# Weight preparation spread over the last attention tiles, layer norm roots moved to GpSimd

**Profile.** How to read it: one execution, slowest core, us unless ns; L and a number is a source line. 1 busy time by engine, 2 the same in 40 slices (tenths; PEclk the granted TensorE clock), 3 DMA queues, 4 the chain that set the end, 5 groups by cost and what they waited for, 6 DMA issues and landing times. The chain is left out here.

```text
span 1077.6 us, 19805 instructions
## 1 busy us (share of the span) xinstructions
PE 853.2 (79%) x6111; PEld 503.1 (47%) x6132; DVE 813.5 (75%) x1512; ACT 657.8 (61%) x1209; POOL 414.8 (38%) x378
## 2 busy tenths in 40 slices
PE   0379999999999985688898779499999997267585
PEld 0235445454455542345555544367666675123242
DVE  5757777778777887378788654748888888869886
ACT  4147777878787664466665255666555557278670
POOL 4455757575666210154445210143333330000056
PEclk9959999999999996699999979589898998589867
DMA  9435343434343300000000020000000000000012
GB/s 319 111 92 128 85 97 78 101 81 95 86 87 90 77 2 1 1 1 1 1 0 1 1 88 6 2 1 1 2 1 0 0 1 1 1 0 1 1 59 97
DMA packets 103493, 48.41 MB, mean 45 GB/s; under 512 B 75384, under 2 KB 98552, under 8 KB 103432
## 3 DMA queue, kind: packets, MB, share of 16 engines
q1 hardware_dynamic: 37384, 43.46, 13.7%
q10 hardware_dynamic: 66048, 4.20, 3.9%
HBM read 34.26 MB, written 12.58 MB: 43 GB/s over the span
## 5 line engine op out<-in xcount | busy, mean ns | idle before, releaser
L571 ACT ACTIVATE probs<-ps_exp,tile_scale 128x512 f32<-128x512 f32 x320 | 210.9, 679 | 86.8 <-PE ps_exp L646 81.6
L386 DVE TENSOR_REDUCE rowmax<-ps_max 128x2 f32<-128x256 f32 (+3 forms) x256 | 201.9, 811 | 29.6 <-PE ps_max L628 28.6
L627 PE MATMUL ps_max<-ks,qs 66*128 66x384 f16 (+3 forms) x512 | 132.9, 315 | 46.8 <-DMA qs<-zeros 26.8
L645 PE MATMUL ps_exp<-qs,ks 66*128 66x384 f16 (+3 forms) x512 | 136.7, 310 | 16.2 <-ACT probs L571 15.7
L1092 POOL TENSOR_TENSOR square<-relu 128x512 f32<-128x512 f32 x64 | 77.3, 1210 | 107.0 <-ACT relu L1060 102.6
L1612 ACT ACTIVATE gate_sb<-c_g,a_t 128x128 f32<-128x128 f32 x256 | 72.8, 368 | 62.3 <-PE c_g L1806 62.0
L628 PE MATMUL ps_max<-mask_qk,ident 128*128 128x128 bf16 x512 | 105.4, 228 | 0.0
L646 PE MATMUL ps_exp<-mask_kq,ident 128*128 128x128 bf16 x512 | 98.6, 224 | 0.0
L645 PEld LDWEIGHTS ps_exp<-qs,ks 66*128 66x128 f16 x512 | 50.9, 99 | 100.1 <-issue 41.4
L659 PE MATMUL ps_out<-probs,vs 128*32 128x512 f32 (+3 forms) x1024 | 92.3, 456 | 2.6 <-issue 1.5
L1796 PE MATMUL c_s<-q_diag,c_xT 128*128 128x512 f32 x128 | 76.3, 680 | 18.3 <-DVE pair L1654 14.2
(11 more groups left out here) (350 smaller groups left out, 1976.0 us busy)
## 6 DMA issues: line engine op xcount, KB each, us to landing
scratch<-parts SPq DMA_DIRECT2D x128, 64.0 KB, 2.5
qs<-scratch SPq DMA_DIRECT2D x64, 128.0 KB
ks<-scratch SPq DMA_DIRECT2D x64, 128.0 KB
c_sb<-in_ctx SPq DMA_DIRECT2D x8, 512.0 KB, 8.8
x_sb<-in_x SPq DMA_DIRECT2D x8, 512.0 KB, 8.8
vs<-in_ctx ACTq DMA_DIRECT2D x32, 128.0 KB, 3.3
out<-x_sb SPq DMA_DIRECT2D x8, 512.0 KB, 2.9
qs<-maxparts SPq DMA_DIRECT2D x64, 4.0 KB, 1.7
```

The costliest lines, as they stand in the source:

```text
L386: nc.vector.tensor_reduce(rowmax[:, t.slot2, :].rearrange("p (g i) -> p g i", i=QB)[:, 2 * h:2 * h + 2, i], ps_max[n % 2][:, :, 0:P * (i + ...
L571: nc.scalar.activation(probs[:, prob_slot(t, e), :], ps_exp[e % 2][:], ACT.Exp, scale=tile_scale[:, t.slot:t.slot + 1]).then_inc(exp_done, 1)
L627: nc.tensor.matmul(o, qs[:, t.slot, g, P * i:P * (i + 1)], ks[:, t.slot, g, 0:P * (i + 1)], start=True, stop=False)
L645: nc.tensor.matmul(o, ks[:, t.slot, g, P * j:P * (j + 1)], qs[:, t.slot, g, P * j:POS], start=True, stop=False)
```

**Timings so far.**

| what | value |
|---|---|
| time, median of 3 | 1075.35 us (1071.76 to 1078.94) |
| the profiled execution's own time | 1079.3 us |
| its span, mean granted TensorE clock | 1077.6 us, 0.896 |
| busy: PE, DVE, ACT, POOL | 853.2, 813.5, 657.8, 414.8 us |
| attention in steady state, 260 to 290 us: PE, DVE, ACT busy | 27.51, 23.19, 23.65 of 30 us |
| end of attention, 400 to 420 us: PE, DVE, ACT busy | 13.37, 18.08, 10.45 of 20 us |
| start of the ternary layer, 420 to 440 us: PE, DVE, ACT busy; granted clock | 9.59, 5.78, 7.44 of 20 us; 0.50 |

**Reference program.**

```python
def _layernorm(x, axis=-1, eps=1e-05):
    m = jnp.mean(x, axis=axis, keepdims=True)
    v = jnp.var(x, axis=axis, keepdims=True)
    return (x - m) / jnp.sqrt(v + eps)

def _bitlinear(x, w_latent):                      # first feed-forward layer
    scale = clip(mean(abs(w_latent), axis=1), 1e-05)
    tern = clip(round(w_latent / scale), -1.0, 1.0)
    return x @ (tern * scale).T

h = _bitlinear(x, w_fc) + gate * (x @ v.T @ fast_b.T @ u.T)
y = _bitlinear(relu(h) ** 2, w_proj)

x = x + xattn0(layernorm(x), ctx, ctx)            # causal softmax attention with rotary positions
x = x + ffn0(layernorm(x))                        # the ternary layer above; w_fc (1024, 256), w_proj (256, 1024)
x = x + xattn1(layernorm(x), ctx, ctx)            # gated linear attention (mLSTM), 8 heads
x = x + ffn1(layernorm(x))                        # int8 feed-forward layer, 704 wide
```

**Patch.**

- The square root on ScalarE, the epsilon inside it and the reciprocal on VectorE become one GpSimd `pow` with exponent -0.5; VectorE adds the epsilon itself. There are still 11 VectorE operations.
- The roots of the ternary layer and of the gates are taken in two turns: the first 28 tiles before the block ends (ahead of the last tile's own output), the last 4 tiles at the start of the next block. So there are eight turns in place of six, with 4, 28, 28, 4, 28, 4, 24 and 8 tiles.
- The preparation of the ternary layer's weights on VectorE is cut into pieces that run between the maxima of tiles 24 to 31; the transposes and stores of the first 13 groups run inside tiles 30 and 31, in a new order.
- The rounding passes change: the pass in place over f32 with two operations and a second to bf16 become a pass f32 to bf16 and a pass bf16 to bf16. The low-rank part is split with fewer passes.

```diff
-def layer_norm_scales(nc, dve, m, sqrt_turn, lo=0, hi=TILES):
+def layer_norm_scales(nc, dve, m, turn, lo=0, hi=TILES):
...
 
-    dve.wait_ge(m.ln_sqrt, sqrt_turn)
-    c.link(nc.vector.reciprocal(rstd, lnw[:, 5, :]))
-
-    c.link(nc.vector.scalar_tensor_tensor(lnw[:, 0, :], lnw[:, 4, :], LN_EPS, rstd, ALU.add, ALU.mult))
-    c.link(nc.vector.tensor_tensor(lnw[:, 2, :], lnw[:, 0, :], rstd, ALU.mult))
+    c.link(nc.vector.tensor_scalar(lnw[:, 4, :], lnw[:, 4, :], LN_EPS, None, ALU.add))
+
+    dve.wait_ge(m.ln_rooted, turn)
+    c.link(nc.vector.tensor_tensor(lnw[:, 0, :], lnw[:, 4, :], lnw[:, 5, :], ALU.mult))
+    c.link(nc.vector.tensor_tensor(lnw[:, 2, :], lnw[:, 0, :], lnw[:, 5, :], ALU.mult))
     c.link(nc.vector.tensor_scalar(lnw[:, 3, :], lnw[:, 2, :], -0.5, 1.5, ALU.mult, ALU.add))
-    c.link(nc.vector.tensor_tensor(rstd, rstd, lnw[:, 3, :], ALU.mult))
+    c.link(nc.vector.tensor_tensor(rstd, lnw[:, 5, :], lnw[:, 3, :], ALU.mult))
     c.link(nc.vector.scalar_tensor_tensor(nmr, lnw[:, 1, :], -0.5, rstd, ALU.mult, ALU.mult))
...
-LN_VAR = 5
-
-
-def layer_norm_roots(nc, act, m, turn, lo=0, hi=TILES):
-
-    act.wait_ge(m.ln_steps, LN_STEPS * (turn - 1) + LN_VAR)
-    nc.scalar.activation(m.lnw[:, 5, lo:hi], m.lnw[:, 4, lo:hi], ACT.Sqrt, bias=m.eps_t[:]).then_inc(m.ln_sqrt, 1)
+LATE = TILES - TB
+LN_VAR = 6
+
+
+def layer_norm_roots(nc, pool, m, turn, lo=0, hi=TILES):
+
+    pool.wait_ge(m.ln_steps, LN_STEPS * (turn - 1) + LN_VAR)
+    nc.gpsimd.tensor_tensor(m.lnw[:, 5, lo:hi], m.lnw[:, 4, lo:hi], m.power[:, lo:hi], ALU.pow).then_inc(m.ln_rooted, 1)
...
+            def prepare_weights(t, n):
+
+                if t == TILES - 8 and n in (1, 2, 3, NM):
+                    at = (1, 2, 3, NM).index(n)
+                    wts.row_sums(weights, 0, 2 * at, 2 * at + 2)
+                if t in (TILES - 7, TILES - 6) and n == 2:
+                    wts.row_sums(weights, 1, t - (TILES - 7), t - (TILES - 7) + 1)
+                if t in (TILES - 7, TILES - 6) and n == NM:
+                    wts.row_scales(weights, t - (TILES - 7))
+                if t == TILES - 5 and n == 1:
+                    wts.rank_parts(weights)
+                if t == TILES - 5 and n == 3:
+                    wts.v_scale(weights)
+                if t == TILES - 4 and n == 1:
+                    dve.wait_ge(rot_steps, ROT_STEPS * TILES)
+                    wts.v_square(weights)
+                if t == TILES - 4 and n == 3:
+                    wts.v_parts(weights)
+                if t == TILES - 4 and n == NM:
+                    wts.picks(weights)
+                if t == TILES - 3 and n in (1, 2):
+                    wts.magic(weights, 0, 4 * n - 4, 4 * n)
+                if t == TILES - 3 and n == 3:
+                    wts.last_parts(weights)
+                if t == TILES - 3 and n == NM:
+                    wts.magic(weights, 1, 0, DC)
+                if t == TILES - 2 and n == 1:
+                    dve.wait_ge(turned_ready, TILES)
+                    dve.wait_ge(hi_ready, TILES)
+                    dve.wait_ge(lo_ready, TILES)
+                    wts.ternary(weights, 0)
+                if t == TILES - 2 and n == NM:
+                    wts.ternary(weights, 1)
+                if t == TILES - 1 and n == 1:
+                    wts.low_parts(weights)
+                if t == TILES - 1 and n == NM:
+                    wts.hidden_bound(weights)
+                if t == TILES and n == 0:
+                    dve.wait_ge(att_steps, ATT_STEPS * LATE)
+                    layer_norm_scales(nc, dve, m, 3, 0, LATE)
...
 
-                if isinstance(t.it, int) and t.n == TILES - 3:
-                    wts.row_scales(weights, 0)
-                    wts.row_scales(weights, 1)
-                if isinstance(t.it, int) and t.n == TILES - 2:
-                    wts.small_parts(weights)
-                if isinstance(t.it, int) and t.n == TILES - 1:
-
-                    dve.wait_ge(turned_ready, TILES)
-                    dve.wait_ge(hi_ready, TILES)
-                    dve.wait_ge(lo_ready, TILES)
-                    dve.wait_ge(rot_steps, ROT_STEPS * TILES)
-                    wts.ternary(weights, 0)
-                    wts.ternary(weights, 1)
-                    wts.low_parts(weights)
 
             steps(dve, step, TILES, RB, AHEAD, 1)
-            dve.wait_ge(att_steps, ATT_STEPS * TILES)
-            layer_norm_scales(nc, dve, m, 3)
-            wts.hidden_bound(weights)
...
@@ -506,15 +533,20 @@
                                         ALU.add).then_inc(att_steps, 1)
 
             def step(t):
+                if isinstance(t.it, int) and t.n == TILES:
+                    layer_norm_roots(nc, pool, m, 3, 0, LATE)
                 if POOL_OUT == 0 and t.plus(-1).inside():
                     add_out(t.plus(-1))
                 if t.plus(5).inside():
                     low_part(t.plus(5))
                 if POOL_OUT == 1 and t.plus(-1).inside():
                     add_out(t.plus(-1))
+                if isinstance(t.it, int) and t.n == SCALES_STEP:
+                    layer_norm_roots(nc, pool, m, 2, TB, TILES)
                 if t.plus(6).inside():
                     rotate(t.plus(6))
 
+            layer_norm_roots(nc, pool, m, 1, 0, TB)
             pool.wait_ge(rope_loaded, 16)
             steps(pool, step, TILES, RB, AHEAD, 1)
...
-            nc.scalar.activation(warm[:], eps_t[:], ACT.Sqrt).then_inc(warmed, 1)
+            nc.scalar.activation(warm[:], wts.ones[:, 0:1], ACT.Exp).then_inc(warmed, 1)
             rows = ks[4 * AD:4 * AD + 2].rearrange("p r g n -> p (r g n)")
             nc.scalar.activation(rows, wts.ones[4 * AD:4 * AD + 2, 0:1].broadcast_to([2, RB * TH * POS]), ACT.Copy).then_inc(keys_padded, 1)
-            layer_norm_roots(nc, act, m, 1, 0, TB)
-
             act.wait_ge(ln_steps, LN_STEPS)
             act.wait_ge(key_steps, KEY_STEPS[0])
             act.wait_ge(padded, PADS)
@@ -575,7 +605,6 @@
                 for e in range(NE):
                     if isinstance(t.it, int) and t.n == SCALES_STEP and e == PREPARE:
 
-                        layer_norm_roots(nc, act, m, 2, TB, TILES)
                         act.wait_ge(ln_steps, 2 * LN_STEPS)
                         act.wait_ge(key_steps, KEY_STEPS[1])
...
-                    if isinstance(t.it, int) and t.n == TILES - 1 and e == WEIGHTS_AT:
+                    if isinstance(t.it, int) and t.n == TILES - 2 and e == LOW_AT:
                         for written in scr_written:
                             act.wait_ge(written, 16 * TH * TILES // 2)
                         wts.turns.scalar(act, 0, wts.LOW)
+                    if isinstance(t.it, int) and t.n == TILES - 1 and e == SMALL_AT:
+                        wts.turns.scalar(act, wts.LOW, wts.SMALL)
+                    if isinstance(t.it, int) and t.n == TILES - 1 and e == FC_AT:
+                        wts.turns.scalar(act, wts.SMALL, wts.BOUND)
 
             steps(act, step, TILES, RB, AHEAD, 1)
-            wts.turns.scalar(act, wts.LOW, wts.LOW + 4)
-            layer_norm_roots(nc, act, m, 3)
-            wts.turns.scalar(act, wts.LOW + 4)
+            wts.turns.scalar(act, wts.BOUND)
...
-                    if isinstance(t.it, int) and t.n == TILES - 1 and e == WEIGHTS_AT:
+                    if isinstance(t.it, int) and t.n == TILES - 2 and e == LOW_AT:
                         pe.wait_ge(max_done, NM * TILES)
                         wts.turns.tensor(pe, 0, wts.LOW)
+                    if isinstance(t.it, int) and t.n == TILES - 1 and e == SMALL_AT:
+                        wts.turns.tensor(pe, wts.LOW, wts.SMALL)
+                    if isinstance(t.it, int) and t.n == TILES - 1 and e == FC_AT:
+                        wts.turns.tensor(pe, wts.SMALL, wts.BOUND)
             steps(pe, step, TILES, RB, AHEAD, 1)
-            wts.turns.tensor(pe, wts.LOW)
+            wts.turns.tensor(pe, wts.BOUND)
 
 
 def rope_tables():
...
+    def row_sums(self, c, which, lo, hi):
+
+        nc, raw, size = self.nc, (self.fc_raw, self.pj_raw)[which], self.sizes[which]
+        if lo == 0:
+            c.eng.wait_ge(self.loaded[("fc", "pj")[which]], 16)
+        c.mark(nc.vector.tensor_reduce(size[:, 0, lo:hi], raw[:, lo:hi, :], AX.X, ALU.add, apply_absolute_value=True))
+
     def row_scales(self, c, which):
 
         nc, raw, size = self.nc, (self.fc_raw, self.pj_raw)[which], self.sizes[which]
-        c.eng.wait_ge(self.loaded[("fc", "pj")[which]], 16)
-        c.link(nc.vector.tensor_reduce(size[:, 0, :], raw[:], AX.X, ALU.add, apply_absolute_value=True))
+        c.sync()
         c.link(nc.vector.tensor_scalar(size[:, 1, :], size[:, 0, :], 1.0 / raw.shape[2], 1e-5, ALU.mult, ALU.max))
         self.ready["scales", which] = c.link(nc.vector.reciprocal(size[:, 2, :], size[:, 1, :]))
 
+    def magic(self, c, which, lo, hi):
+
+        nc, raw, size = self.nc, (self.fc_raw, self.pj_raw)[which], self.sizes[which]
+        for b in range(lo, hi):
```

(116 more changed lines are left out.)

**Predicted.** The prediction took VectorE to bound attention's end and GpSimd's root to decide the outcome: -11 + 6 + 5 + 5 + 3 + 1 + 1 = +10 us, +5 with pieces hidden, so 1080 us, range 1062 to 1091 us.

**Effect.** Change in run time: +1.1%.

The kernel after takes 1086.22 us (median of 8, 1083.23 to 1088.28), the kernel before 1075.66 us in the same comparison (median of 8, 1071.67 to 1078.94). The ratio is 1.0106, with a 95% interval of 1.0081 to 1.0131: slower by 10.6 us. The profiled execution of after took 1083.23 us, at the lower end of its runs, that of before 1079.3 us, just above the highest of its eight runs, so the two spans are only 3.9 us apart (1081.5 against 1077.6 us). What follows goes by the lengths of stretches, not by the spans.

The account below looks back on a forecast made before the run.

Parts of the forecast that it names:

- pieces of this hidden: Whole kernel: parts of the summed +10 us loss run hidden beside other work, leaving +5 us.
- The cost of a root: GpSimd's power at 28 columns: time goes mostly by column, about 6 us, between bounds of 1.0 and 7.0 us.
- The rival: GpSimd's power: 1.01 us mostly fixed, 28 columns take 1.5 to 2 us, end at 1067 us; no separate chance given.
- The mLSTM's two turns: Behind the mLSTM: about 5 us lost in the 24-column turn; the last turn shares 2 to 3 us.
- The ternary layer's end: VectorE's 3.31 us gap is too short for a 6 us root: 1 us lost, not 3 gained; gates lose 1.
- Tiles 24 to 29 slow a little: Late attention: VectorE's weight work, about 18 us, goes into tiles with some 2 us slack each; slowing counted within the 11 us.
- the end of attention: After the last maximum, VectorE bounds: 11 us gained if the root were cheap, 6 of them taken back by the root.
- The 11 us: Attention's end: net gain from moved weight work, TensorE's early groups and 28 tiles' early scales, if the root were cheap.
- The root near the start: Second root turn, 28 columns, early in the attention: VectorE waiting behind GpSimd's power costs about 5 us.
- the short turns: The two short root turns on the path: VectorE's waiting for GpSimd's power costs 2 to 3 us together.

**Why the prediction was right on the whole, with several terms mis-sized.**

The change makes the kernel 1.06% slower (1086.2 against 1075.7 us), because the layer norms' roots, moved to GpSimd as a power, take their time by column and VectorE stands in line behind them. With the eight roots put back on ScalarE and everything else of the change kept, the ratio to the kernel before was 1.0002 (0.9972 to 1.0032); with the power put alone into the kernel before it was 1.018 (1.0138 to 1.0221). The forecast was 1080 us with a range of 1062 to 1091 us, and named this cause. In part that was luck. The terms added up to +10 us, near the measured +10.6 us, because errors of opposite sign cancelled. The step from there to +5 us, for "pieces of this hidden", had no row behind it and missed: the time is 6 us above the one forecast, and slower by over 1% had been given 0.28, within 1% 0.45.

- **The cost of a root, sized about right.** The prediction's first question was what the power costs at full width. The kernel before shows the power only on 4 columns, 1.01 us. The prediction had to choose between a fixed cost (1.0 us) and a cost by column (7.0 us) for 28 columns, and took 6. It is 1.01, 1.64, 4.16 and 4.81 us for 4, 8, 24 and 28 columns. The rival, a mostly fixed cost of 1.5 to 2 us for 28 columns and an end at 1067 us, is out. The Trainium skill, "GPSIMD Engine Reference", section 3.1, gives 4497 ns for a `tensor_tensor` add over 2048 elements; an estimate from it is 2.2 ns an element. For plain operations this trace agrees (0.62 us for 256 elements a partition, 2.4 ns each), but the power in the same instruction costs 158 ns for each, about 70 times as much.
- **The mLSTM's two turns, about right.** Behind the mLSTM, the third layer, one root covers 24 columns and a second the last 8. 5 us was forecast for the first and part of 3 us for the last. The stretch that holds both grew from 46.61 to 52.07 us in the change, to 52.03 us with the power alone, and stood at 46.57 us with the roots back. This is the clearest mark of the root in the traces: VectorE sets the pace there, so its waits of 4.35 and 1.82 us, in place of 0.45 and 0.44 us, come through nearly whole.
- **The ternary layer's end, right in kind, too small in size.** Here the prediction set the root of 28 columns against a gap of 3.31 us in VectorE's work ahead of the last batch. The gap was too short, as forecast: the scaling of the last batch's output starts at 613.97 us, right behind the scales, while VectorE had stood 4.98 us for the root. With the roots back the stretch from there to the gates' first product is 5.0 us shorter. Forecast was a loss of 1 us at the layer's end and of 1 us in the gates; the stretch that holds both grew by 4.85 us. The difference is an operation on 4 columns at the gates' start that takes 3.44 us where its like takes 0.17 us. It runs beside a copy of 96x4096 on GpSimd (621.44 us, 3.62 us long) and ends 0.02 us behind it. It is there with roots on either engine (3.56 us, beside the same copy), and it ate what the split of the scales would have gained: with a cheap root the stretch is 16.82 us, against 16.98 us before. The prediction had put small VectorE operations into the block's first microseconds and had not asked what GpSimd does there; before, VectorE stands idle during that copy.
- **The failed step: "Tiles 24 to 29 slow a little".** The prediction set the weight pieces against some 2 us of slack of VectorE in each tile. The steps up to tile 28's output take 67.78 us in place of 60.65 us, 7.1 us more. With the weight pieces alone in the kernel before they take 67.08 us, so this is not the power's doing. Two things add up to it. The rows of busy time for these steps, for the kernel before, for the change with its roots back on ScalarE, and for the change, show both (columns: stretch, PE, PEld, DVE, ACT, POOL busy, granted clock, DMA share, GB/s):

```profile
318.81:379.46 60.65, 57.66 (x580) 31.52 (x579) 47.97 (x83) 45.23 (x77) 26.06 (x28) 1.00 0.37 80
```

```profile
318.16:384.08 65.92, 60.40 (x590) 31.97 (x588) 58.71 (x119) 47.14 (x80) 26.04 (x28) 1.00 0.34 74
```

```profile
320.53:388.31 67.78, 63.18 (x590) 33.25 (x588) 58.55 (x119) 47.07 (x80) 26.07 (x28) 0.95 0.33 72
```

  The first is VectorE's own list. With the granted clock at 1.00, as before, the steps take 65.92 us, 5.3 us more. VectorE got 10.7 us of work more (58.71 against 47.97 us), and its idle time shrank only from 12.7 to 7.2 us. What it waited for (us in total, times, longest), before and with the roots back:

```profile
DVE rowmax L386 <- PE ps_max L628: 5.9, 15, 0.6
DVE stats L408 <- POOL x_sb L505: 3.2, 6, 0.8
DVE turned L378 <- POOL rot L491: 3.2, 3, 1.2
```

```profile
DVE stats L409 <- POOL x_sb L533: 3.2, 6, 0.8
DVE turned L379 <- POOL rot L519: 2.5, 3, 1.0
DVE rowmax L387 <- PE ps_max L658: 0.6, 2, 0.3
```

  So only the 5.9 us in which VectorE waited for TensorE's maxima could be filled; the waits for GpSimd stayed, 6.4 us before and 5.7 us with the pieces. The slack that counted was 1 us a tile and not 2, and behind it VectorE sets the pace: TensorE, idle for 3.0 us of these steps before, is idle for 5.5 us.

  The second is the granted clock. In the change it fell to 0.50, its lower level (1.2 GHz), for some 7 us around tile 24's output, just after TensorE had twice stood 0.5 to 0.6 us for VectorE's maxima. While it was low TensorE was busy without a gap and did fewer products (stretches of 2 us below), and VectorE stood 2.61 us for it, in a place where it does not wait at all with the roots back:

```profile
342.00:344.00 2.00, 1.41 (x11) 0.83 (x9) 2.00 (x4) 1.81 (x4) 0.00 (x0) 0.77 0.47 95
...
346.00:348.00 2.00, 2.00 (x11) 0.21 (x9) 1.29 (x2) 0.93 (x2) 2.00 (x2) 0.50 0.04 8
...
350.00:352.00 2.00, 2.00 (x27) 1.00 (x26) 2.00 (x2) 0.69 (x1) 1.59 (x2) 1.00 0.00 0
```

```profile
349.92 2.36 DVE L387 TENSOR_REDUCE rowmax<-ps_max 128x2 f32<-128x1024 f32 x2 [2.61 <-PE ps_max L659]
```

  In the four traces with the weight pieces (the fourth is of the change with its roots back and the last layer's loads issued later) the steps took 65.92, 67.08, 67.78 and 70.27 us at a mean granted clock of 1.00, 0.97, 0.95 and 0.93; in the two without them 60.65 us both times, at 1.00. Why the clock fell is not shown. That VectorE's list sets the pace was read from the traces too; no run moved a single piece.

  So the end of attention gained less than was counted. The 11 us are there behind tile 28's output (51.21 to 39.97 us with the pieces alone), though part of them is TensorE's work moved ahead of that output (588 weight loads in place of 579). Net of the slower tiles 4.8 us remain in the trace, and the timed ratio of the pieces alone is 0.9977 (0.9950 to 1.0004). In the change the root of 28 columns and the lower clock take most of that back: from tile 22's output to the first norm it is 111.86 us before and 110.60 us after. With the roots back and the clock at 1.00 in these steps it is 105.36 us; 3.4 of these 5.2 us lie behind tile 28's output, where VectorE waits 4.99 us for the root. Forecast was 5 us less than before, measured are 1.3.
- **The root near the start, too large.** 5 us were forecast for the first root of 28 columns, that of tiles 4 to 31, taken early in the attention. VectorE does wait 5.00 us for it, and ScalarE's next projection starts at 58.04 in place of 54.02 us, 4 us later. But tile 0's output is transposed only 1.2 us later (87.31 against 86.07 us), and 0.9 us later with the power alone. So most of the delay was absorbed while the pipeline filled. Three traces of one session gave 83.90 and 85.30 us with ScalarE's roots and 86.97 us with the power, so a cost of 1 to 3 us is all that can be said.

In sum +10 us stood against a measured +10.6 us. The stretches in which the change acts add up to about the same in the two traces: +1.2 at the start, +0.5 in the tiles behind it, -1.3 at attention's end, +4.9 at the ternary layer's end and +5.5 behind the mLSTM are +10.8 us. The other stretches are 6.9 us shorter in the trace of the change; the two traced runs lie 3.6 us above the median (before) and 3.0 us below it (after), so that much is the runs' own spread. The end of attention gave some 4 us less than counted and the ternary layer's end cost some 3 us more, while the start cost some 4 us less and the short turns some 2 us less.

Open: the power alone costs 19.8 us by the medians and 11.2 us by the stretches of two traces; and with the roots back the four stretches holding roots are 15.9 us shorter than in the change (2.0, 3.4, 5.0 and 5.5 us), while the two ratios to the kernel before say about 11 us, on two chips. The direction and the rank of the causes do not hang on this.

**What to carry to other kernels.**

Before an operation moves to another engine because its latency looks small, measure it at the width at which it will run: here 1.01 us on 4 columns became 4.81 us on 28, on an engine that was idle, with VectorE waiting in line. Not all of an engine's idle time in a pipeline is room for other work: of some 2 us a tile only the 1 us spent waiting for TensorE could be filled, and the waits for GpSimd stayed. Count new work against the waits by their cause and not against the busy share. Where small operations move into a gap, look at what the neighbouring engines do in it: here a copy on GpSimd held one of them up for over 3 us. And two changes that are made together are worth a run each: the weight pieces alone stood at 0.9977 (0.9950 to 1.0004) of the kernel before, and the power hid whatever they gain.

**What the runs showed of the hardware.**

- GpSimd's power: 1.01, 1.64, 4.16, 4.81 and 5.42 us for 4, 8, 24, 28 and 32 columns of 128 partitions, 0.158 us a column; an exponent spread from one column costs the same (4.15 us for 24). ScalarE's square root takes 0.28 to 0.32 us for any of these.
- A VectorE operation that reads two operands from SBUF can be held up until a GpSimd operation that is under way ends. In the block of the gates, one such operation on 4 columns took 3.44 or 3.56 us in three kernels, where its like takes 0.16 to 0.25 us: it started 0.06 to 0.20 us behind GpSimd's copy of 96x4096 (3.59 to 3.62 us) and ended 0.02 or 0.03 us behind it. It stayed so when no load had been issued yet. An operation with one operand, started 0.01 us ahead of the copy, took its usual 0.17 us. Where the kernel has no such operations there, as before, VectorE idles at that time and nothing is seen. The kernel before shows the same in its mLSTM, where an operation that takes 0.15 us elsewhere ends 0.01 us behind a GpSimd product (timelines of GpSimd and VectorE):

```profile
881.08 3.61 POOL L1555 TENSOR_TENSOR q_diag<-c_xT,own 128x2048 f32<-128x2048 f32 x1
881.84 2.86 DVE L1717 TENSOR_TENSOR cw<-cw 128x4 f32<-128x4 f32 x1
884.74 0.16 DVE L1718 TENSOR_TENSOR cw<-cw 128x4 f32<-128x4 f32 x1
```

- The same steps of six tiles took 65.92, 67.08, 67.78 and 70.27 us in four traces with the same weight pieces, at a mean granted clock of 1.00, 0.97, 0.95 and 0.93. The first and the last are of kernels that differ only in loads issued over 200 us later, on two chips.
